# Paged attention: two transfers moved to ScalarE's queue, two copies moved to VectorE, and one more unit between scores, transposes and values

**Profile.** The page is one execution under the profiler, slowest core; times in us unless marked ns, Lnnn a source line. Parts: engine busy times, 40 slices in busy tenths (PEclk is TensorE's granted clock), DMA queues, the critical chain, the costliest instruction groups (busy, mean ns, idle before and its releaser), DMA issues. The chain is left out here.

```text
span 1552.2 us, 30158 instructions
## 1 busy us (share of the span) xinstructions
PE 1438.6 (93%) x8091; PEld 1186.1 (76%) x8091; DVE 924.0 (60%) x2415; ACT 710.6 (46%) x1924; POOL 739.5 (48%) x860
## 2 busy tenths in 40 slices
PE   2889789999899999999999999899999999899998
PEld 2868447888678888888787888678888888787777
DVE  8634651776566766676442677566666666445443
ACT  1011123666566666666211666556666666322211
POOL 6141241666666667675400566667667676100300
PEclk9989899999999999999999999999999999999999
DMA  5700325100567777776313110277777777311101
GB/s 177 276 33 1 116 67 153 43 28 27 156 194 209 212 202 213 207 209 171 95 47 122 55 48 24 81 201 209 207 202 211 208 212 209 119 47 54 65 27 41
DMA packets 190839, 201.00 MB, mean 129 GB/s; under 512 B 26531, under 2 KB 150467, under 8 KB 189636
## 3 DMA queue, kind: packets, MB, share of 16 engines
q1 hardware_dynamic: 163332, 118.44, 25.5%
q0 software_dynamic: 27456, 81.95, 18.8%
HBM read 189.72 MB, written 10.57 MB: 129 GB/s over the span
## 5 line engine op out<-in xcount | busy, mean ns | idle before, releaser
L1735 DVE CUSTOM_DVE_ANT_0 smin<-sps,mask 128x576 f32<-128x576 f32 x256 | 193.9, 758 | 207.4 <-PE sps L1602 205.6
L1578 POOL DMA_INDIRECT vb<-in_vrows,vidx x256 | 247.4, 966 | 120.9 <-issue 84.1
L1630 PE MATMUL ops<-pT,vb 128*128 128x128 f32 x2048 | 271.3, 276 | 2.0 <-DMA vb<-in_vrows,vidx 2.0
L1454 POOL TENSOR_TENSOR qc<-qc,qs 128x256 f32<-128x256 f32 x160 | 158.6, 1010 | 224.5 <-DVE qs L1434 224.3
L1676 ACT COPY pT<-tps 128x512 f32<-128x512 f32 x256 | 149.8, 585 | 252.0 <-PE tps L1612 249.0
L1630 PEld LDWEIGHTS ops<-pT,vb 128*128 128x128 f32 x2048 | 249.5, 192 | 2.5 <-DMA vb<-in_vrows,vidx 2.5
L1573 POOL DMA_INDIRECT kq<-in_kpages,kidx x186 | 180.4, 970 | 87.9 <-POOL vidx L1566 50.1
L1700 ACT ACTIVATE pm<-smin,low 128x544 f32<-128x544 f32 x256 | 191.8, 749 | 5.0 <-DVE low L1735 4.5
L1600 PE MATMUL sps<-kq 128*128 128x288 f32 x512 | 171.4, 416 | 23.6 <-DMA kq<-in_kpages 20.3
L1316 PE MATMUL pq<-wh,x3h 128*128 128x512 f32 x384 | 158.8, 413 | 4.1 <-PEq L153 4.1
L1612 PE MATMUL tps<-cst,pm 128*128 128x128 f32 x1024 | 154.6, 274 | 3.7 <-DVE pm L1753 3.7
(11 more groups left out here) (348 smaller groups left out, 2487.9 us busy)
## 6 DMA issues: line engine op xcount, KB each, us to landing
kq<-in_kpages SPq DMA_DIRECT2D x832, 64.0 KB
kq<-in_wqkv SPq DMA_DIRECT2D x48, 256.0 KB, 2.7
toep<-scratch_kpad SPq DMA_DIRECT2D x16, 512.0 KB, 5.2
worw<-in_wo SPq DMA_DIRECT2D x28, 256.0 KB, 2.7
rtab<-scratch_ropetab SPq DMA_DIRECT2D x2, 2048.0 KB, 10.3
scratch_vnew<-qc SPq DMA_DIRECT2D x64, 64.0 KB, 1.8
vb<-in_vrows,vidx POOLq DMA_INDIRECT x256
vn<-scratch_vnew SPq DMA_DIRECT2D x64, 64.0 KB
```

Of the source, the lines that this page charges most:

```text
L1454: half = pool.tensor_tensor(cos_part[:, :, o], cos_part[:, :, o], sin_part[:, :, 1 - o], ALU.add)
L1578: pool.indirect_dma_start(vb[:, s, c, :], None, vrows, bass.IndirectOffsetOnAxis(vidx[:, s, c:c + 1], 0)).then_inc(v_in[s], 16)
L1630: last = pe.matmul(ops[:, s, h * P:(h + 1) * P], vb[:, s, c, h * HD:(h + 1) * HD], pT[:, us, c * P:(c + 1) * P], start=(h == 0 and c == 0) ...
L1735: dve.tensor_tensor_reduce(out=sm[:, us, :].rearrange("p (j n) -> p j n", j=2), in0=sps[:, us, :, 0:CA], in1=mask[:].rearrange("p (j n) -> ...
```

**Starting point.**

| what | value |
|---|---|
| time, median of 3 runs | 1553.81 us |
| profiled execution's own time | 1554.41 us |
| its span in the trace | 1552.2 us |
| mean granted TensorE clock | 0.984 |
| PE busy | 1438.6 us (93%) |
| DVE busy | 924.0 us (60%) |
| ACT busy | 710.6 us (46%) |
| POOL busy | 739.5 us (48%) |
| HBM traffic | 129 GB/s over the span |

**Reference program.**

```python
kc = k_cache[block_table].reshape(bsz, L, HK, D)      # L = 16 pages * 32 = 512
vc = v_cache[block_table].reshape(bsz, L, HK, D)
k_all = jnp.concatenate([kc, k], axis=1)
v_all = jnp.concatenate([vc, v], axis=1)
scores = jnp.einsum('bqhd,bkhd->bhqk', q, k_all) * SCALE
scores = jnp.where(valid[:, None, None, :], scores, -1e+30)
probs = jax.nn.softmax(scores, axis=-1)
o = jnp.einsum('bhqk,bkhd->bqhd', probs, v_all)
return jnp.einsum('bse,de->bsd', o.reshape(bsz, seqlen, HQ * D), Wo)
```

**Modification.** The last key page of each batch and the new values are issued from ScalarE's queue. The two copies that ScalarE made for each batch (`fetch`, the queries into the key buffer, and `out`, the finished output out of PSUM) are made by VectorE. TensorE transposes unit u - 3 and computes the values of unit u - 4 in step u; the parts for the new tokens (`turn_fresh`, `values_fresh`) are one step later too. GpSimd's code is unchanged.

```diff
-def read_pages(k, b):
+def read_pages(k, b, end):
...
-        k.table[0:1, bass.ds(b * NPP + PG, NPP - PG)], engines=[mybir.EngineType.SP], min_val=0, max_val=PAGES - 1,
+        k.table[0:1, bass.ds(b * NPP + PG, end - PG)], engines=[mybir.EngineType.SP], min_val=0, max_val=PAGES - 1,
...
         @block.sync
-            def new_values(b, s):
-
-                sp.dma_start(vn[:, s, :], vnew[bass.ds(b * HH * NS, HH * NS), :]).then_inc(vn_in[s], 16)
...
-                        pages = read_pages(k, b)
+                        pages = read_pages(k, b, NPP - 1)
                         if not first:
                             sp.wait_ge(qk_done, (b - 1) * HH)
                         load_pages(k, sp, hh, pages, kq[s], k_in[s])
-                        if not first:
-                            sp.wait_ge(fresh_done, b - 1)
-                        new_values(b - 1, 1 - s)
...
         @block.tensor
                     scores(i, m, first)
-                    if not (first and m < 2):
-                        turn((m - 2) % NU, u - 2)
-                    if m % HH == 1 and not (first and m < HH):
+                    if not (first and m < 3):
+                        turn((m - 3) % NU, u - 3)
+                    if m % HH == 2 and not (first and m < HH):
                         turn_fresh(j * 2 + 1 - m // HH, 1 - m // HH)
-                    if not (first and m < 3):
-                        values(i if m >= 3 else i - 1, (m - 3) % NU, u - 3)
-                    if m % HH == 2 and not (first and m < HH):
+                    if not (first and m < 4):
+                        values(i if m >= 4 else i - 1, (m - 4) % NU, u - 4)
+                    if m % HH == 3 and not (first and m < HH):
                         values_fresh(j, 1 - m // HH)
...
         @block.scalar
-            def fetch(b, s):
-            def out(b, s):
+            def last_page(b, s):
+
+                page = act.value_load(k.table[0:1, bass.ds(b * NPP + NPP - 1, 1)], min_val=0, max_val=PAGES - 1)
+                act.dma_start(kb[s][:, NPP - 1], kpages[bass.ds(page, 1)].rearrange("o p (h t) -> (o p) h t", h=HH)).then_inc(k_in[s], 16)
+
+            def new_values(b, s, first):
+
+                if not first:
+                    act.wait_ge(fresh_done, b - 1)
+                act.dma_start(vn[:, s, :], vnew[bass.ds(b * HH * NS, HH * NS), :]).then_inc(vn_in[s], 16)
...
+                    if not (first and m < 3):
+                        keep((m - 3) % NU, u - 3)
                     if not (first and m < 2):
-                        keep((m - 2) % NU, u - 2)
                         act.wait_ge(rv_ready, u - 1)
...
-                    if m % HH == 1 and not (last and s == 1):
-                        fetch(i * 2 + s + 1, 1 - s)
-                    if m % HH == 3 and not (first and m < HH):
-                        out(j * 2 + 1 - s, 1 - s)
+                    if m % HH == 0 and not (last and s == 1):
+                        last_page(b + 1, 1 - s)
+                    if m % HH == 1:
+                        new_values(b, s, first)
...
         @block.vector
+            def fetch(b, s):
...
+                dve.tensor_copy(kq[s][:, NPP * HH:, :], k.qkT[:, bass.ds(b, 1)].rearrange("p o h n -> p (o h) n"))\
+                    .then_inc(kq_ready, 1)
...
+                    if h == 1 and not (last and s == 1):
+                        fetch(b + 1, 1 - s)
...
-                    if m % HH == 1 and not (first and m < HH):
+                    if m % HH == 2 and not (first and m < HH):
                         keep_fresh(j * 2 + 1 - m // HH)
+                    if m % HH == 0 and not first:
+                        out(b - 2, s)
...
+            def out(b, s):
+
+                dve.wait_ge(fresh_done, b + 1)
+                dve.tensor_copy(k.qkT[:, bass.ds(b, 1), HH:, :].rearrange("p o g n -> p (o g n)"), ops[:, s, :]).then_inc(o_kept, 1)
```

More of the change, by code:

```diff
@@ L1300, in _ @@
                     sp.dma_start(wraw[:, c, :], wsrc[hh, j, :, c, :]).then_inc(wraw_in[c], 16)
-            pages = read_pages(k, 0)
+            pages = read_pages(k, 0, NPP)
             sp.wait_ge(wlow, (GROUPS - 2) * KC)
@@ L1546, in body @@
                         load_pages(k, sp, hh, pages, kq[s], k_in[s])
-                        if not first:
-                            sp.wait_ge(fresh_done, b - 1)
-                        new_values(b - 1, 1 - s)
             peeled(sp, NB // 2, body)
-            sp.wait_ge(fresh_done, NB - 2)
-            new_values(NB - 1, 1)
             sp.wait_ge(qk_done, (NB - 1) * HH)
@@ L1660, in _ @@
             U = NB * HH
+            turn(NU - 3, U - 3)
+            values(NB // 2 - 1, NU - 4, U - 4)
             turn(NU - 2, U - 2)
@@ L1676, in keep @@
                 act.copy(pT[:, us, :], tps[:, 0, :]).then_inc(pT_kept, 1)
-            def fetch(b, s):
-                if not isinstance(b, int) or b >= 2:
-                    act.wait_ge(qk_done, (b - 1) * HH)
-                act.copy(kq[s][:, NPP * HH:, :], k.qkT[:, bass.ds(b, 1)].rearrange("p o h n -> p (o h) n")).then_inc(kq_ready, 1)
-            def out(b, s):
-                act.wait_ge(fresh_done, b + 1)
-                act.copy(k.qkT[:, bass.ds(b, 1), HH:, :].rearrange("p o g n -> p (o g n)"), ops[:, s, :]).then_inc(o_kept, 1)
-            fetch(0, 0)
+            def last_page(b, s):
[5 more added lines that the diff above has]
+                act.dma_start(vn[:, s, :], vnew[bass.ds(b * HH * NS, HH * NS), :]).then_inc(vn_in[s], 16)
             def body(i, first, last):
@@ L1692, in body @@
                     us, u = m % 2, i * NU + m
-                    s, j = m // HH, i if m >= HH else i - 1
+                    s, b = m // HH, i * 2 + m // HH
+                    if not (first and m < 3):
+                        keep((m - 3) % NU, u - 3)
                     if not (first and m < 2):
-                        keep((m - 2) % NU, u - 2)
                         act.wait_ge(rv_ready, u - 1)
@@ L1709, in _ @@
             body(NB // 2 - 1, False, True)
+            keep(NU - 3, NB * HH - 3)
             keep(NU - 2, NB * HH - 2)
             keep(NU - 1, NB * HH - 1)
-            out(NB - 1, 1)
         @block.vector
@@ L1719, in _, with body @@
             dve.wait_ge(blank_done, 1)
-            def body(i, first):
+            def fetch(b, s):
+                if not isinstance(b, int) or b >= 2:
+                    dve.wait_ge(qk_done, (b - 1) * HH)
+                dve.tensor_copy(kq[s][:, NPP * HH:, :], k.qkT[:, bass.ds(b, 1)].rearrange("p o h n -> p (o h) n"))\
+                    .then_inc(kq_ready, 1)
+            fetch(0, 0)
+            def body(i, first, last):
                 for m in range(NU):
@@ L1760, in keep_fresh @@
                 dve.tensor_tensor(fT[:], bc(tps[:, 1, 0:P], 1, HH), bc(k.c("block4"), 2, P), ALU.mult).then_inc(fT_kept, 1)
-            peeled(dve, NB // 2, body)
+            def out(b, s):
+                dve.wait_ge(fresh_done, b + 1)
+                dve.tensor_copy(k.qkT[:, bass.ds(b, 1), HH:, :].rearrange("p o g n -> p (o g n)"), ops[:, s, :]).then_inc(o_kept, 1)
+            body(0, True, False)
+            with dve.Fori(1, NB // 2 - 1) as i:
+                body(i, False, False)
+            body(NB // 2 - 1, False, True)
             scale(NU - 1, NB * HH - 1, NB - 1)
+            out(NB - 2, 0)
             keep_fresh(NB - 1)
+            out(NB - 1, 1)
     k.end_phase(ctx, True)
```

**Forecast.** The prediction took the GpSimd gather chain to bind at 10.9 us per batch against TensorE's 10.4: about 60 batches gave +30 us, gaps about +4, page waits already counted, so 1587 us, range 1560 to 1604.

**Outcome.** Change in run time: +4.1%.

The kernel after takes 1620.14 us (median of 4 runs, 1617.21 to 1625.33), the kernel before in the same comparison 1553.18 us (1547.86 to 1560.66). The ratio is 1.041, with a 95% interval from 1.0379 to 1.0442: slower by 67 us. The forecast was 1587 us in a range up to 1604; the side was right, the size was half.

The account below looks back on a forecast made before the run.

Parts of the forecast that it names:

- the side: Whole kernel: predicted slower with chance 0.80, faster 0.13, within half a per cent 0.07.
- the waits for direct key pages: Attention stages: TensorE's waits for key pages, about 17 us in both stages, should go as the pages come earlier.
- TensorE's pace: Attention stages: TensorE is nearly always busy and takes 10.43 us for a batch of four units.
- VectorE's two extra copies and ScalarE's transfers: Each batch: the extra unit of distance covers VectorE's two copies, and ScalarE is not near its limit.
- The chain over GpSimd: Attention stages: buffer release one unit later, about 2.3 us, lengthens two batches from 19.6 to 21.9 us and binds everywhere.
- The chain makes 10.9 us of every batch: Attention stages: the chain of 21.9 us for two batches sets 10.9 us per batch, against TensorE's 10.4.
- The sum: Whole kernel: about 60 batches x (10.9 - 10.4) = +30 us, and about +4 for gaps, giving 1587 us.
- longer gaps: GpSimd: some gaps between value gathers, 1.8 us more than usual, now cost in full, about +4 us.
- the term that was in the sum: Attention stages: the binding chain's cost, +30 us over about 60 batches and about +4 for gaps.

**Why the side was right and the size was half.**

The main cause of the measured outcome: with the extra unit of distance, TensorE frees a value buffer one unit (2.25 us) later. GpSimd issues its gathers in one order, values of one batch and then keys of the next, so the key gathers start later as well, and TensorE waits for them before the scores of every second batch, 66.2 us in 34 waits. Behind about half of those waits the granted clock is also low for some us, which is 29 of the 67 us: with throw-away matmuls in the waits the clock stayed at 1.00 and the kernel took 1590.79 us instead of 1620.14. With only the distance taken back the kernel takes 1528.66 us against 1555.93 for the kernel before; with nothing but that release made one unit later in the kernel before, it takes 1614.81 us. With GpSimd's key gathers issued ahead of the value gathers, and the extra unit kept, it takes 1535.49 us.

Step by step:

- *TensorE bounds the attention passes, and the waits for direct key pages are there to be won.* Right. With the transfers and copies moved and the distance left alone the kernel wins 27 us. The prediction put the recorded waits at about 17 us; they were 20.3 us over the whole span and fell to 2.9, and the gain is larger than that. The 10.43 us a batch that the prediction took for TensorE's pace hold such waits: its own work is 9.97 us (19.93 us for two batches in a kernel where throw-away matmuls covered the waits, their own time taken off).
- *VectorE's two extra copies and ScalarE's transfers do not bind.* Right. Even without the extra unit TensorE waited for VectorE's probabilities only twice, 1.1 us in all, in the first pass. The prediction gave the extra unit a part in covering the copies; the run shows that they do not need it.
- *The chain over GpSimd (values that free a buffer, four value gathers, three key gathers, scores of the batch after next) goes from 19.6 to 21.9 us for two batches and binds.* Right. At full clock six pairs of batches took 21.88 us each. With the key gathers put ahead of the value gathers, and everything else as in the kernel after, the time fell to 1535.49 us.
- *The chain makes 10.9 us of every batch.* Right as a mean, and silent on where the wait lands. From 474 us on one batch of a pair starts without a wait that the profile shows, and the other carries all of it, 1.0 us growing to 2 in one piece. Behind stops of about that size the clock fell, which is the next point.
- *The sum: 60 x 0.5 us plus 4 for longer gaps, 1587 us.* This is the step that failed. It was worked out at full clock throughout, and a term was missing. Behind a wait of 2.28 us the granted clock was 0.66 over 5 us, the first score matmul took 1.32 us instead of 0.75, and the values that free the buffer ended 11.02 us after the scores instead of 9.37. The slow stretch lies inside the very chain that binds, so it delays the next gathers as much as it delays TensorE, and the next wait is no shorter: the seven pairs of batches in the first pass that began like this took 23.95 us each. In the second pass the clock fell behind nine of fifteen waits. With 1.7 us of throw-away matmuls in each such wait the clock stayed at 1.00 and the time was 1590.79 us, against 1620.14 without them. So the missing term is 29 us; the term that was in the sum, 34 us, measured 35 (1590.79 against 1555.93).

The range ended at 1604 us because nothing in it stood for a change of the clock. The Trainium skill, "TensorE: Matmul & The Clock Gate", section "HAM oscillation — how this bites in real kernels", describes a loop whose waits for data keep bringing the slow clock back. The trace agrees in kind for the first pass: of eight waits in a row from 585.41 to 753.03 us, of 1.90 to 3.11 us, each was followed by a score matmul of 1.09 to 1.32 us instead of 0.75. In the second pass six waits of 1.80 to 2.09 us were followed by a granted clock of 1.00.

**What to carry to other kernels.**

Before deepening a pipeline, list every buffer whose release moves with it, and follow what the releasing wait blocks in the waiting engine's own order; here keys that needed no value buffer stood behind it. When a chain is found to bind, add up where its slack lands: idle time that lands in one piece on TensorE can cost nearly as much again in clock (here 29 us beside 35), and where the slowed work lies inside the chain that ends in the wait, the wait does not shrink by it. If a change bundles several edits, the part that removes a measured wait (here the moved transfers) is worth running alone, since the part meant to protect it can carry the loss.

**What the runs showed of the hardware that was not expected.**

- The same size of wait did and did not go with a fall of the clock. Waits of 1.77, 1.83 and 2.00 us at 517.89, 539.91 and 562.11 us were followed by a score matmul at full speed. The first fall after the start of the pass came at 585.41 us, behind a wait of 3.11 us, and then each wait of the first pass, from 1.90 us on, was followed by one:

```profile
562.11 0.75 PE L1591 MATMUL sps<-kq 128*128 128x288 f32 x2 [2.00 <-DMA kq<-in_kpages,kidx]
...
585.41 1.26 PE L1591 MATMUL sps<-kq 128*128 128x288 f32 x2 [3.11 <-DMA kq<-in_kpages,kidx]
...
609.16 1.13 PE L1591 MATMUL sps<-kq 128*128 128x288 f32 x2 [1.90 <-DMA kq<-in_kpages,kidx]
```

- A long wait is not needed for the first fall, and once fallen the clock can come back. In the second pass a wait of 2.03 us at 1084.28 us left it at 1.00 and one of 2.00 us at 1106.47 us was followed by 0.66 over 5 us; it was 1.00 again behind waits of 1.84 us at 1177.83 and 2.09 us at 1200.11. What decides it is open.

- The longer wait goes back to a gap on GpSimd that is not part of the kernel's waits. Between two value gathers there are usually 0.30 us; in this pair there are 2.09:

```profile
572.28 0.95 POOL L1569 DMA_INDIRECT vb<-in_vrows,vidx  x1 [2.48 <-PE ops L1621]
575.33 0.96 POOL L1569 DMA_INDIRECT vb<-in_vrows,vidx  x1 [2.09 <-issue]
```

Such a gap stands in the kernel before too (2.09 us before the value gather at 567.57 us). What makes it is not known from these runs, and whether the clock would have fallen in the first pass without it was not tried.

- A throw-away float32 matmul of 128 x 512 costs TensorE 0.86 us of its time (3.43 us for four), although one row of it in the profile shows 0.59 us (at 429.82 us in the kernel with two of them): the profile keeps two rows for each such matmul, eight for four of them, and they overlap.
